# A two-layer graph attention kernel: mask bytes stored as two halves of two bytes a row, and weight sides 200 columns apart

### Which function is being tuned?

```python
# x: 4096 x 64, adj: 4096 x 4096 of 0 and 1
def layer(h, adj, a, slope):
    src, dst = h @ a[:64, 0], h @ a[64:, 0]
    e = src[:, None] + dst[None, :]
    e = where(e > 0, e, slope * e)
    e = where(adj > 0, e, -9e15)
    return softmax(e, axis=1) @ h

x = layernorm(x + layer(x, adj, a0, 0.01))
Wh = x @ W
x = layernorm(x + elu(layer(Wh, adj, a1, 0.2)))
```

### What does the change do?

The byte of chunk `b`, row `i` lay at `4*i + b` in a step's 2048 bytes; it now lies at `1024*(b // 2) + 2*i + b % 2`. To give the mask the same order, an adjacency word is transposed as two 16-bit halves with a bf16 identity, 8 transposes where 4 of 32-bit words stood. The two sides of a weight row and of a PSUM tile start 200 columns apart, before 196.

```diff
-WP = WC + 1
+WP = 200
...
-        neg = sb("neg", [P, SR, ROWS, NB], I8)
-        pos = sb("pos", [P, MR, ROWS, NB], I8)
+        neg = sb("neg", [P, SR, NB * ROWS], I8)
+        pos = sb("pos", [P, MR, NB * ROWS], I8)
...
-        tb = ps("tb", [P, TI, P], F32)
+        tb = ps("tb", [P, 2, TI, P], BF16)
...
+        enc16 = enc[:, :, :, :].bitcast(BF16)
+        packs16 = packs[:, :, :, :].bitcast(BF16)
+        turned32 = tb[:, :, :, :].rearrange("p h t i -> p (h t i)").bitcast(U32)
+        halves = dict(h=2, b=NB // 2)
+        signed = neg[:, :, :].rearrange("p r (h i b) -> p r h i b", **halves)
+        neg8 = neg[:, :, :].bitcast(E5M2).rearrange("p r (h i b) -> p r h i b", **halves)
+        pos8 = pos[:, :, :].bitcast(E5M2).rearrange("p r (h i b) -> p r h i b", **halves)
...
-                    ins = nc.scalar.activation(neg[:, k % SR, :, b], srcb[:, q % 2, :], ACT.Sign,
+                    ins = nc.scalar.activation(signed[:, k % SR, b // 2, :, b % 2], srcb[:, q % 2, :], ACT.Sign,
                                                bias=dcol[:, layer, c:c + 1])
...
-                for t in range(TI):
-                    ins = nc.tensor.transpose(tb[:, t, :], words[:, t, :], ident[:, :])
+                for h in range(2):
+                    for t in range(TI):
+                        ins = nc.tensor.transpose(tb[:, h, t, :], words[:, t, h:2 * P:2], ident16[:, :])
...
-                                acc[t][:, side * WP:side * WP + WC], m[:, t * P:(t + 1) * P, b],
+                                acc[t][:, side * WP:side * WP + WC], m[:, b // 2, t * P:(t + 1) * P, b % 2],
```

More of the change, by code:

```diff
@@ L253, in fast_attention @@
         mask_pairs = mask_t[:, :, :, :].rearrange("p q u i -> p (q u) i")
[L254 to L257, removed]
+        enc16 = enc[:, :, :, :].bitcast(BF16)
+        packs16 = packs[:, :, :, :].bitcast(BF16)
+        turned32 = tb[:, :, :, :].rearrange("p h t i -> p (h t i)").bitcast(U32)
+        neg32, pos32 = neg[:, :, :].bitcast(U32), pos[:, :, :].bitcast(U32)
+        halves = dict(h=2, b=NB // 2)
+        signed = neg[:, :, :].rearrange("p r (h i b) -> p r h i b", **halves)
+        neg8 = neg[:, :, :].bitcast(E5M2).rearrange("p r (h i b) -> p r h i b", **halves)
+        pos8 = pos[:, :, :].bitcast(E5M2).rearrange("p r (h i b) -> p r h i b", **halves)
         part = scr[:, 0, :].rearrange("p (t s c) -> p t s c", t=TI, s=2)
@@ L819, in extract @@
                 apart(dve, q)
-                nc.vector.tensor_scalar(mask_t[:, q, m, :], tb[:, :, :].rearrange("p t i -> p (t i)").bitcast(U32),
+                nc.vector.tensor_scalar(mask_t[:, q, m, :], turned32,
                                         WORD, None, ALU.bitwise_and).then_inc(masked, 1)
@@ L825, in extract_single @@
                 dve.wait_ge(turned, k + 1)
-                words, kept = tb[:, :, :].rearrange("p t i -> p (t i)").bitcast(U32), mask_t[:, 0, k // KP, :]
+                words, kept = turned32, mask_t[:, 0, k // KP, :]
                 if k % KP == 0:
@@ L1307, in turn_single @@
                 pe.wait_ge(adj_landed[k // KP][k % KP], 16)
-                turn_words(enc[:, k // KP, :, k % KP * P:(k % KP + 1) * P], k)
+                turn_words(enc16[:, k // KP, :, k % KP * 2 * P:(k % KP + 1) * 2 * P], k)
             def turn_pair(q, m):
                 pe.wait_ge(packed, pairs(q, m))
-                turn_words(packs[:, m % 2, :, :].bitcast(F32), pieces(q, m) - 1)
+                turn_words(packs16[:, m % 2, :, :], pieces(q, m) - 1)
             def spread_rows(Q, bank):
```

### What does the profiler show before the change?

How to read it: one execution, slowest core, us unless ns; L and a number is a source line. 1 busy time by engine, 2 the same in 40 slices (tenths; PEclk the granted TensorE clock), 3 DMA queues, 4 the chain that set the end, 5 groups by cost and what they waited for, 6 DMA issues and landing times.

```text
span 418.6 us, 11741 instructions
## 1 busy us (share of the span) xinstructions
PE 391.8 (94%) x4386; PEld 380.1 (91%) x4386; DVE 362.4 (87%) x707; ACT 383.6 (92%) x609; POOL 261.6 (62%) x316
## 2 busy tenths in 40 slices
PE   4889999999999999999999999999999999999970
PEld 2878899999999999999998989999999999999960
DVE  3899888998888898888999988898989989898783
ACT  4999998989989899998999899999999999999930
POOL 5854394794959959596771219485757575766731
PEclk9999999999999999999999999999999999999995
DMA  7999949999999999999600000000000000000000
GB/s 137 103 105 105 105 29 105 97 80 92 73 99 93 82 104 65 107 78 99 59 15 0 27 2 2 2 27 2 27 2 27 2 25 0 25 0 27 2 26 16
DMA packets 39165, 21.67 MB, mean 52 GB/s; under 512 B 2128, under 2 KB 39120, under 8 KB 39120
## 3 DMA queue, kind: packets, MB, share of 16 engines
q0 software_dynamic: 33792, 16.78, 51.0%
q1 hardware_dynamic: 4240, 3.25, 2.7%
q10 hardware_dynamic: 1088, 1.05, 0.7%
HBM read 69.31 MB, written 2.10 MB: 171 GB/s over the span
## 4 chain that ended last, share of the span: by engine, by line
ACT 39%; PE 18%; DVE 15%; issue 14%; POOL 11%; DMA 1%; ACTq 0%; DVEq 0%; POOLq 0%
ACT neg L726 38%; PE acc L1406 14%; DVE neg L955 4%; DVE pos L967 2%; DVE split L938 2%; POOL scr L417 1%; PE tb L1302 1%; POOL scr L398 1%; DMA x_chunks<-in_x 1%; POOL scr L414 1%; POOL scr L396 1%; POOL scr L425 1%; DVE bst L998 1%; DVE packs L812 1%; POOL scr L401 1%
## 5 line engine op out<-in xcount | busy, mean ns | idle before, releaser
L726 ACT ACTIVATE neg<-srcb,dcol 128x512 int8<-128x512 f32 x512 | 357.1, 1195 | 0.0
L1406 PE MATMUL acc<-wmov,pos 128*128 128x195 bf16 x2000 | 347.6, 246 | 6.6 <-DVE pos L967 4.7
L1406 PE MATMUL acc<-wmov,neg 128*128 128x195 bf16 x2000 | 347.6, 248 | 0.0
L1406 PEld LDWEIGHTS acc<-wmov,pos 128*128 128x128 fp8e5 x2000 | 196.4, 98 | 12.3 <-DVE pos L967 8.4
L1406 PEld LDWEIGHTS acc<-wmov,neg 128*128 128x128 fp8e5 x2000 | 193.5, 97 | 2.7 <-issue 1.0
L955 DVE SCALAR_TENSOR_TENSOR neg<-mask_t,neg 128x512 uint32<-128x512 uint32 x128 | 103.2, 806 | 15.6 <-ACT neg L726 13.8
L967 DVE SCALAR_TENSOR_TENSOR pos<-mask_t,neg 128x512 uint32<-128x512 uint32 x128 | 103.7, 810 | 13.4 <-PE acc L1406 0.5
L537 POOL DMA_DIRECT2D enc<-in_adj x64 | 49.2, 771 | 7.8 <-DVE packs L812 2.9
L396 POOL TENSOR_TENSOR scr<-scr,acol 128x260 f32<-128x260 f32 x14 | 13.3, 949 | 60.0 <-issue 44.7
L983 DVE TENSOR_REDUCE scr<-acc 128x130 f32<-128x390 f32 x60 | 30.5, 554 | 0.7 <-PE acc L1406 0.5
L379 POOL TENSOR_TENSOR split<-val,bcol 128x520 f32<-128x520 f32 x15 | 16.3, 1090 | 22.5 <-DVE scr L441 11.5
(11 more groups left out here) (156 smaller groups left out, 316.0 us busy)
## 6 DMA issues: line engine op xcount, KB each, us to landing
enc<-in_adj POOLq DMA_DIRECT2D x64, 256.0 KB, 11.4
x_chunks<-in_x ACTq DMA_DIRECT2D x4, 256.0 KB, 5.5
x_rows<-xout SPq DMA_DIRECT2D x8, 128.0 KB, 5.8
resid<-x_rows SPq DMA_DIRECT2D x8, 128.0 KB, 2.2
out<-xout SPq DMA_DIRECT2D x8, 128.0 KB, 1.7
resid<-in_a SPq DMA_DIRECT2D x1, 64.0 KB, 4.5
ablk<-in_a SPq DMA_DIRECT2D x4, 0.2 KB, 5.9
resid<-in_w SPq DMA_DIRECT2D x2, 16.0 KB, 6.4
```

The source lines that it names most:

```text
L726: ins = nc.scalar.activation(neg[:, k % SR, :, b], srcb[:, q % 2, :], ACT.Sign, bias=dcol[:, layer, c:c + 1])
L1406: ins = nc.tensor.matmul(acc[t][:, side * WP:side * WP + WC], m[:, t * P:(t + 1) * P, b], wmov[:, layer, c, side * WP:side * WP + WC], sta ...
```

### How long did it take before?

| | value |
|---|---|
| median time | 422.04 us |
| the profiled execution: its time / its span | 420.33 us / 418.6 us |
| TensorE matmul busy | 391.8 us (94%), x4386 |
| TensorE weight load busy | 380.1 us (91%) |
| ScalarE busy | 383.6 us (92%) |
| VectorE busy | 362.4 us (87%) |
| transposes of packed words, `tb` from `packs` | x112, 272 ns each, 16.7 us busy |
| transposes of single words, `tb` from `enc` | x32, 275 ns each, 4.9 us busy |
| sign activation, 512 bytes a partition | x512, 1195 ns each, 357.1 us busy |
| mean granted TensorE clock | 0.99 |

### What happened to the run time?

The kernel now needs 1.3% less time.

The changed kernel takes 416.96 us (median of 4 runs, 416.29 to 417.36) where the kernel before took 422.32 us beside it: a ratio of 0.9873, 95% interval 0.9844 to 0.9903. That is 5.4 us less.

A forecast was written before the change was run, and what follows sets the result against it. TensorE was taken to bound the kernel where the change acts, with ScalarE right behind; 422.0 us less 4.5 us from the products' pitch, transposes and VectorE unchanged, gave 417.5 us, range 408 to 425 us.

The forecast's parts named there:

- The pitch of TensorE falls by 1.1 ns: On TensorE's products: about a third of some 3 ns excess in the 85 ns spacing returns, 4.5 us over 4,096 products.
- The nearer bytes of the weights and the evener sides share in the pitch: On TensorE's products: both layout changes together were taken to give back 1.1 ns a product, with no split between them.
- TensorE bounds the kernel, ScalarE is right behind: In layer 1: products take 2.72 us a step, activations 2.65 us, so a gain of either engine alone brings little.
- ScalarE writes two apart may cost it less: On ScalarE's byte writes: if cheaper, it stops capping layer 1; if not, part of the 4.5 us is lost.
- The transposes cost no more: On TensorE, 36 pieces: eight 16-bit transposes at half the 0.109 us pitch take 0.44 us again, so no change counted.
- The rival, loads that pace them at 85 ns: Transposes paced by loads: 0.24 us more in each of 36 pieces, ending about 430.7 us; slower had 0.19.

### Why was the prediction right in its time and wrong in its main cause?

The main cause of the gain is ScalarE's write. With its sign bytes written two apart instead of four, and nothing else changed, the kernel took 417.97 us where the kernel before took 422.83 us beside it, and the body of the kernel, from the first sum of PSUM tiles to that of the last supertile, fell by 4.3 of the 6.3 us that the whole change saves there. The sides 200 columns apart give the other 2.0 us.

- *The time.* 417.5 us was forecast in a range of 408 to 425 us, as faster; 416.96 us was measured.
- *The pitch of TensorE falls by 1.1 ns, which gives 4.5 us over 4,096 products.* The size of the pitch was nearly right and its worth was not: it fell by 1.0 ns, from 85.2 to 84.2 ns, but with the sides moved alone, at this shorter pitch, the kernel took 421.87 us beside 422.83 us, and the interval of the ratio holds 1. Only with ScalarE relieved did it give 2.0 us. That is about 2,048 products at 1.0 ns, one layer of the two, and 1.8 of the 2.0 us came after layer 0: from sum to sum the middle supertiles of layer 1 shrank from 22.03 us (sign write alone) to 21.77 us (sign write and sides), while those of layer 0 stayed at 24.88 and 24.89 us. In three supertiles of layer 0, some 74 us, the time between products beyond their pitch, transposes included, grew from 8.4 to 9.2 us: there the shorter pitch became longer gaps. What sets the pace of layer 0 now was not isolated; VectorE is busy for 112.5 of 125 us there.
- *The nearer bytes of the weights and the evener sides share in the pitch.* Only the sides do. With the weights read two bytes apart and nothing else, the products stayed at 85.1 ns and the time at 421.68 us.
- *TensorE bounds the kernel, ScalarE is right behind; relief of ScalarE only keeps the gain of TensorE from being capped.* This is the step that failed. It compared 2.72 us of products in a step with 2.65 us of activations and gave the lead to the larger.

  The 2.65 us was too small. It was read from an entry of the chain that is counted from 261.22 us, where the activation before ended, though the first of its 31 activations had started at 260.90 us. In the trace the activations start 0.675 us apart and end 0.683 us apart, 2.73 us a step. The 2.71 us by which the chain repeats, read as three activations and a wait, are four activations without a wait: they start at 330.77, 331.45, 332.12 and 332.80 us, and the next step's at 333.48 us. With one exponential more in each supertile, 0.30 us from its start to the next, ScalarE ended the signs of a supertile of layer 1 every 22.13 to 22.17 us and was never idle, while a supertile takes 22.03 us at the old pitch of the products and 21.77 us at the new one once ScalarE has time to spare. So ScalarE led there, and the shorter pitch alone had nothing to win.

  VectorE waited 13.8 us for ScalarE's bytes over the kernel. What TensorE lost by it hides in busy times that look full: TensorE was busy for 22.46 us of a supertile of 22.46, where 256 products at 85.2 ns are 21.8 us and the rest of its work is some 0.2 us.

  That either engine alone brings little in the middle of layer 1 held: over five supertiles the sign write took off 0.43 us, and the sides alone nothing. But the sign write also took off 1.96 us in layer 0, 0.82 us at the change of layer and 1.08 us in the last stretch, and the sum had no term for these. How ScalarE's lateness costs time in layer 0, where it was busy for 120 of 125 us before and for 105 us after, was not taken apart. The share of the chain, 39% ScalarE against 18% TensorE, pointed the right way and got no term either.
- *ScalarE writes two apart may cost it less.* They did: from start to start an activation took 0.675 us before and 0.569 us with the sign write changed. Written next to each other they cost the same as two apart.
- *The transposes cost no more.* Right: eight of 16 bits take 0.61 us, four of 32 bits took 0.60 us, and with only the sign write and the sides changed, and the 32-bit transposes kept, the body took 348.12 us against 348.17 us with the whole change. The rival, loads that pace them at 85 ns, did not come: (0.61 - 0.219) / 7 is 56 ns a transpose.

That the time came out close is luck: 4.5 us was summed from one engine where 4.3 and 2.0 us came from two, and some of this was lost to TensorE's clock at the start, which stood at 1.2 GHz for nearly all of the time between 15 and 25 us in the traced run after and at full speed in the one before.

On writing bytes with gaps, the Trainium skill, page "SBUF — State Buffer", section "Door 1: The DMA port swizzle", says that SBUF is accessed in lines of 16 bytes, that two or more accesses to a line run at full bandwidth, and that 1-byte elements can so be strided up to 16 for free. By that rule bytes four apart, four to a line, should cost what bytes two apart do. The traces disagree for ScalarE's output: an activation took 0.675 us four apart and 0.569 us two apart, and the same 779 ns length two apart as one apart. The measurement decides.

### What carries over to other kernels?

When two engines are both busy all of a stretch, price the relief of each, and of both together: here ScalarE's was worth 4.3 us alone, TensorE's shorter pitch nothing that can be told from none alone and 2.0 us after it. Read an engine's rate from the starts and ends of its instructions: an entry of the chain that left out 0.3 us at its head made ScalarE look 3% faster (0.664 against 0.683 us), and the two engines were closer together than that. An engine that interleaves small outputs into a word for the next one's sake can pay for it on its own write; a layout in halves, two bytes to a row, kept the 32-bit mask operations and gave the write back its rate.

### What did the runs show of the hardware beyond that?

- ScalarE's activation from PSUM to int8 of 512 elements a partition is slower by 106 ns (0.675 against 0.569 us from start to start) at a stride of four bytes than at two; strides of two and one are alike. Why, at what stride it begins, and whether the read from PSUM takes part, was not tried.
- The length of an activation is not its cost. In layer 1 of the kernel before, with starts 0.675 us apart and no pause, the lengths grew from 1055 ns at 260.90 us to 1728 ns at 326.69 us; with the sign write changed they begin at 672 ns again after each pause.
- Products of 195 columns start 84.2 ns apart with the sides at 200 columns and 85.2 ns at 196. Both the weights' rows in SBUF and the tiles in PSUM moved with that, and they were not separated.
- A 32-bit transpose of 128 x 128 words has a pitch of 109 ns and one of 16-bit halves, read two apart, of 56 ns, so moving the same bits costs the same either way.
- All four runs of the changed kernel had a mean granted clock of 0.976 to 0.978, while the kernel before showed from 0.977 to 0.990 over 19 runs. In the traced run the clock fell to 1.2 GHz from 15 to 25 us. TensorE had idled before that for two arrivals of adjacency data, 0.62 and 0.71 us, but in the traced run before, with gaps of 0.51 and 0.67 us, the clock stayed up. Whether the change makes the fall likelier is open. The granted clock does not show every slow start: in the traced runs with the sign write alone and with the sign write and the sides it reads 1.00 from 15 to 25 us, yet 16 products of 4 columns took 3.41 us there, nearly the 3.52 us that they took in the changed kernel at 0.50 and not the 1.85 us of the kernel before, and the first sums came at 49.90 and 49.52 us.
